# Bias rows added at the evacuation, near products ordered across quarters, loads reordered

### What does this kernel compute?

```python
OFFSETS = sorted(set(range(0, 33)) | {48, 64, 96, 128, 192})   # D=128, H=16 heads of 8
x = layernorm(x)                       # xn, the input of both blocks
# attention block on xn
h = _ln(xn, ln1_g, ln1_b)
q, k, v = split(h @ qkv_w + qkv_b, 3)
scores[..., i] = (q * shift(k, OFFSETS[i])).sum(-1) * scale + pos_bias[i]   # -inf where token < offset
alpha = softmax(scores)                # over the 38 offsets
out = sum_i alpha[..., i] * shift(v, OFFSETS[i])
attn_out = out * sigmoid(h @ gate_w + gate_b) @ out_w + out_b
x1 = xn + attn_out
attn = x1 + gelu(_ln(x1, ln2_g, ln2_b) @ fc1_w + fc1_b) @ fc2_w + fc2_b
# mixture of 8 experts on xn, top 2 of a softmax router
gu = einsum('th,ehf->tef', xn, gate_up) + gate_up_bias
glu = min(gu[:I], 7) * sigmoid(1.702 * min(gu[:I], 7))
down = einsum('tei,eih->teh', (clip(gu[I:], -7, 7) + 1) * glu, down_proj) + down_bias
y = x + attn + (down weighted by the router's top two)
```

### What was edited?

The matmuls that put the bias rows of q and k into PSUM go, with their split row and ones. The rows come instead as broadcast columns of the gate weights' load; VectorE adds the bias of k (zeros for v) as it copies the far keys and values out of PSUM (ScalarE copied them before), and GpSimd adds the scaled bias of q in a further operation. The band of the first block comes ready from the host, so VectorE's small correction goes; its load is larger (256 KB, 144 KB before) and stands behind the first weights in SyncE's queue, not in ScalarE's. The loads of `down`, its bias, `out_w` and `fc1` are issued behind the six shifts, `fc2` behind the router weights, `xt` ahead of the second half of the experts' weights. Both `keys_values` precede `logits`; near products alternate between the two blocks (quarters of the output's partitions) of a bank; `maxima_to_tokens` follows `near_values(3)`; GpSimd does the second far product after the masked maxima.

```diff
 # sync
                 sp.dma_start(xo[:], x_own).then_inc(S["xo_in"], 16)
                 sp.dma_start(wa[:], w_first).then_inc(S["wa_in"], 16)
+                sp.dma_start(ca[:], first_consts).then_inc(S["ca_in"], 16)
+                sp.dma_start(wgr[:, 0:3 * D], w_gate).then_inc(S["wg_in"], 16)
                 sp.dma_start(wr[:], router).then_inc(S["wr_in"], 16)
-                sp.dma_start(wg[:], w_gate).then_inc(S["wg_in"], 16)
                 sp.dma_start(cl[:], late_consts).then_inc(S["cl_in"], 16)
                 sp.dma_start(gu[:, 0:half, :], gate_up[:, 0:half, :]).then_inc(S["gu_in0"], 16)
+                sp.dma_start(xt_sb[:], xt).then_inc(S["xt_in"], 16)
                 sp.dma_start(gu[:, half:, :], gate_up[:, half:, :]).then_inc(S["gu_in1"], 16)
-                sp.dma_start(down_sb[:], down).then_inc(S["down_in"], 16)
-                sp.dma_start(db[:], down_bias).then_inc(S["db_in"], 16)
-                sp.dma_start(xt_sb[:], xt).then_inc(S["xt_in"], 16)
-                sp.dma_start(outw[:], out_w).then_inc(S["outw_in"], 16)
-                sp.dma_start(fc1_sb[:], fc1).then_inc(S["fc1_in"], 16)
-                sp.dma_start(fc2_sb[:], fc2).then_inc(S["fc2_in"], 16)
...
+                sp.dma_start(down_sb[:], down).then_inc(S["down_in"], 16)
+                sp.dma_start(db[:], down_bias).then_inc(S["db_in"], 16)
+                sp.dma_start(outw[:], out_w).then_inc(S["outw_in"], 16)
+                sp.dma_start(fc1_sb[:], fc1).then_inc(S["fc1_in"], 16)
...
+                sp.dma_start(fc2_sb[:], fc2).then_inc(S["fc2_in"], 16)
 # gpsimd
-                pool.wait_ge(S["row_hi"], 1)
-                pool.wait_ge(S["bias_zero"], 1)
-                P.tensor_tensor(bias_row[32:33, :], row_raw[:], bias_row[0:1, :].bitcast(fp32), ALU.subtract
-                                ).then_inc(S["bias_done"], 1)
-                pool.wait_ge(S["bias_done"], 1)
...
+                pool.wait_ge(S["wg_in"], 16)
+                link(P.tensor_scalar(q_row_s[:], q_row, SCALE, None, ALU.mult))
...
-                for t in range(OWN_TILES):
-                    far_scores(t)
+                pool.wait_ge(S["q_copied"], 1)
+                P.tensor_tensor(q_tok[:], q_tok[:], q_row_s[:].unsqueeze(1).to_broadcast([128, OWN_TILES, D]), ALU.add
+                                ).then_inc(S["qtok_done"], 1)
+                far_scores(0)
...
                                 ).then_inc(S["nmask_done"], 1)
+                far_scores(1)
 # scalar
-                far_evac(0)
                 q_masked(0)
                 act.wait_ge(S["logit_sh"], 1)
                 A.activation(logit[:], logit[:], ACT.Exp).then_inc(S["logit_exp"], 1)
-                far_evac(1)
 # vector
-                V.tensor_tensor(sc[0][:, 0, :, 0:BLOCK], sc[0][:, 0, :, 0:BLOCK],
-                                ca[:, A_START:A_START + BLOCK].unsqueeze(1).to_broadcast([128, HG, BLOCK]), ALU.add
-                                ).then_inc(S["start_done"], 1)
+                def far_evac(p):
+                    dve.wait_ge(S["far_ps"], p + 1)
+                    V.tensor_tensor(kvf[:, 8 * p:8 * p + 5:4].rearrange("p s k n -> p s (k n)"),
+                                    bank(B_FAR[p]).rearrange("p (s n) -> p s n", s=2),
+                                    kv_row.unsqueeze(1).to_broadcast([128, 2, 2 * D]), ALU.add).then_inc(S["far_ev"], 1)
+
+                dve.wait_ge(S["wg_in"], 16)
+                dve.wait_ge(S["row_zero"], 1)
+                far_evac(0)
+                far_evac(1)
 # tensor
-                    add_row(bank(B_FAR[p]).rearrange("p (i n) -> p i n", i=2)[:, :, 0:D], D)
...
-                    add_row(bank(B_GATE, OWN, 2 * OWN).rearrange("p (t n) -> p t n", t=OWN_TILES), 0)
...
-                    for s in range(SC_BLOCKS * b, SC_BLOCKS * b + SC_BLOCKS):
-                        g, t = s % 4, s // 4
-                        for hg in range(HG):
-                            for half in range(2):
+                    for hg in range(HG):
+                        for half in range(2):
+                            for s in range(SC_BLOCKS * b, SC_BLOCKS * b + SC_BLOCKS):
+                                g, t = s % 4, s // 4
...
-                pe.wait_ge(S["bias_done"], 1)
                 keys_values(0)
+                keys_values(1)
                 logits()
-                keys_values(1)
...
-                maxima_to_tokens()
                 near_values(2)
                 near_values(3)
+                maxima_to_tokens()
```

More of the change, by code:

```diff
@@ L42 @@
 X_ID = OWN_TILES * D
-A_BAND, A_START = 0, HG * WINDOW
-N_A = A_START + BLOCK
+A_FIRST, A_BAND = 0, HG * WINDOW
+N_A = A_BAND + HG * WINDOW
 C_G1, C_B1, C_G2, C_B2, C_BQ, C_BK, C_BV, C_BG, C_OB, C_F2B = range(10)
@@ L59, with build @@
 N_L = C_OBR + D
-def build(nc, x_own, x_halo, xt, first_consts, w_first, w_gate, late_consts, row, router, gate_up, down, down_bias, fc1, fc2, out_w, out, w_rows):
-    fp32, fp32r = mybir.dt.float32, mybir.dt.float32r
+def build(nc, x_own, x_halo, xt, first_consts, w_first, w_gate, late_consts, router, gate_up, down, down_bias, fc1, fc2, out_w, out, w_rows):
+    fp32 = mybir.dt.float32
     ALU, ACT, AX = mybir.AluOpType, mybir.ActivationFunctionType, mybir.AxisListType
@@ L77, in build @@
         ca = sb("ca", [128, N_A])
-        row_raw = sb("row_raw", [1, 2 * D])
+        q_row_s = sb("q_row_s", [128, D])
         wa = sb("wa", [128, 3 * D + N_C])
-        wg = sb("wg", [128, D])
+        wgr = sb("wgr", [128, 4 * D])
         cl = sb("cl", [128, N_L])
@@ L90, in build @@
         cb = wa[:, 3 * D:]
+        wg, q_row, kv_row = wgr[:, 0:D], wgr[:, D:2 * D], wgr[:, 2 * D:4 * D]
         out_bias = sb("out_bias", [128, 1])
@@ L98, in build @@
         gate_bias = sb("gate_bias", [128, 1])
-        bias_row = sb("bias_row", [40, 2 * D], fp32r)
-        ones = sb("ones", [40, 128], fp32r)
         stats = sb("stats", [128, TILES, 6])
@@ L175, in build @@
         N_TOK = bank(B_NTOK, 0, OWN_TILES * HEADS).rearrange("p (t n) -> p t n", t=OWN_TILES)
-        names = ("xo_in xh_in wa_in wg_in cl_in warm_done opened band_done start_done kbd_dve kbd_act ca_in row_in wr_in gu_in0 gu_in1 down_in db_in fc1_in fc2_in outw_in xt_in stored "
-                 "dve_chain pool_chain consts_done bias_zero kbd_zero zeroed row_hi bias_done stats_done aggr_done "
+        names = ("xo_in xh_in wa_in wg_in cl_in warm_done opened band_done kbd_dve kbd_act ca_in wr_in gu_in0 gu_in1 down_in db_in fc1_in fc2_in outw_in xt_in stored "
+                 "dve_chain pool_chain consts_done row_zero kbd_zero zeroed stats_done aggr_done "
                  "sd1_done sd0_done sdh_done inv1_done inv0_done invh_done rs_done z_done xn_done z_tr xn_tr h_own h_halo xnt_done q_ps k_ps qtok_ps logits_ps "
-                 "qm_dve qm_act qtok_done gate_tanh gate_done logit_rd logit_sh logit_exp equal_done greater_done logit_sum rank_done w_done sc_ps near_max near_sh "
+                 "qm_dve qm_act q_copied qtok_done gate_tanh gate_done logit_rd logit_sh logit_exp equal_done greater_done logit_sum rank_done w_done sc_ps near_max near_sh "
                  "near_exp nmask_done probt_done v_ps v_done far_ps far_ev far_shift far_bias far_prod sfar_sum sfar_done ntok_ps expo_sh expo_done "
@@ L238, in link @@
                     pool.wait_ge(S["pool_chain"], chain[0])
-                pool.dma_start(row_raw[:], row).then_inc(S["row_in"], 16)
-                P.memset(bias_row[:].bitcast(fp32), 0.0).then_inc(S["bias_zero"], 1)
-                P.memset(ones[:].bitcast(fp32), 1.0)
+                P.memset(wgr[:, 3 * D:], 0.0).then_inc(S["row_zero"], 1)
                 P.memset(kbd[:], 0.0).then_inc(S["kbd_zero"], 1)
@@ L352, in _ @@
                 act.dma_start(xh[:], x_halo).then_inc(S["xh_in"], 16)
-                act.dma_start(ca[:], first_consts).then_inc(S["ca_in"], 16)
                 act.wait_ge(S["warm_done"], 1)
@@ L362, in band_out @@
                         act.wait_ge(S["far_ev"], b - 1)
-                    A.copy(sc[b].rearrange("p s g w -> p s (g w)"), ca[:, A_BAND:A_BAND + HG * WINDOW].unsqueeze(
-                        1).to_broadcast([128, SC_BLOCKS, HG * WINDOW])).then_inc(S["band_done"], 1)
+                    band = ca[:, A_BAND:A_BAND + HG * WINDOW].unsqueeze(1).to_broadcast([128, SC_BLOCKS, HG * WINDOW])
+                    if b == 0:
+                        band = ca[:].rearrange("p (s n) -> p s n", s=SC_BLOCKS)
+                    A.copy(sc[b].rearrange("p s g w -> p s (g w)"), band).then_inc(S["band_done"], 1)
                 own, halo = slice(TILES - OWN_TILES, TILES), slice(0, TILES - OWN_TILES)
@@ L379, in _ @@
                 A.activation(scratch[:, 1:2], warm[:, 0:1], ACT.Exp)
-                act.wait_ge(S["bias_zero"], 1)
-                act.wait_ge(S["row_in"], 16)
-                A.copy(bias_row[0:1, :], row_raw[:]).then_inc(S["row_hi"], 1)
                 act.wait_ge(S["ca_in"], 16)
@@ L393, in _ @@
                 band_out(1)
```

(34 more changed lines are left out.)

### What did one profiled run look like?

How to read it: one execution, slowest core, us unless ns; L and a number is a source line. 1 busy time by engine, 2 the same in 40 slices (tenths; PEclk the granted TensorE clock), 3 DMA queues, 4 the chain that set the end, 5 groups by cost and what they waited for, 6 DMA issues and landing times.

```text
span 46.5 us, 1045 instructions; the slowest of 8 cores (45.2 to 46.5 us)
## 1 busy us (share of the span) xinstructions
PE 38.9 (84%) x363; PEld 27.4 (59%) x363; DVE 32.2 (69%) x91; ACT 28.7 (62%) x62; POOL 26.2 (56%) x47
## 2 busy tenths in 40 slices
PE   0999999479999999879967999996998837999900
PEld 0332247168885968479827986654782504989800
DVE  2006969784639989984397989999999999504220
ACT  0570359999599692998060089999397494391000
POOL 1990065499377981007999969870969665330000
PEclk9999999999999999999999999999999999999999
DMA  0389999989997999500001669200000000000011
GB/s 0 38 303 93 237 210 157 144 226 367 408 393 252 208 219 216 118 22 7 7 0 42 162 226 416 78 0 0 0 0 7 0 0 0 0 0 14 0 57 56
DMA packets 3654, 5.44 MB, mean 117 GB/s; under 512 B 560, under 2 KB 2752, under 8 KB 3648
## 3 DMA queue, kind: packets, MB, share of 16 engines
q1 hardware_dynamic: 3184, 5.02, 41.1%
q10 hardware_dynamic: 432, 0.34, 2.7%
q0 software_dynamic: 32, 0.00, 0.0%
HBM read 4.31 MB, written 0.14 MB: 96 GB/s over the span
## 4 chain that ended last, share of the span: by engine, by line
PE 32%; DVE 26%; DMA 9%; issue 8%; SPq 7%; POOL 6%; ACT 6%; POOLq 0%; DVEq 0%; ACTq 0%
PE ps L752 10%; DMA kvf<-kvf 9%; PE ps L792 5%; SPq L212 4%; PE ps L951 4%; DVE sfar L633 4%; PE ps L960 4%; POOL prod L305 3%; DVE th L589 3%; PE ps L860 3%; SPq L214 3%; DVE ofar L671 3%; DVE z L723 2%; PE ps L847 2%; DVE prod L651 2%
## 5 line engine op out<-in xcount | busy, mean ns | idle before, releaser
L323 POOL TENSOR_TENSOR act_w<-th,w_rep 128x256 f32<-128x256 f32 x8 | 6.2, 785 | 3.7 <-DVE th L589 3.7
L847 PE MATMUL ps<-xn_t,gu 128*128 128x256 f32 x32 | 8.2, 392 | 0.0
L847 PEld LDWEIGHTS ps<-xn_t,gu 128*128 128x128 f32 x32 | 5.7, 189 | 1.0 <-issue 0.3
L752 PE MATMUL ps<-warm 128*128 128x512 bf16 x12 | 5.0, 589 | 1.2 <-DVE warm L497 1.2
L430 ACT ACTIVATE up<-ps,up_bias 128x256 f32<-128x256 f32 x8 | 3.9, 493 | 2.3 <-PE ps L847 2.3
L305 POOL TENSOR_TENSOR prod<-q_tok,kvf 128x640 f32<-128x640 f32 x2 | 3.0, 1544 | 3.6 <-DMA kvf<-kvf 3.6
L860 PE MATMUL ps<-act_w,down_sb 128*128 128x256 f32 x16 | 4.7, 399 | 0.3 <-POOL act_w L323 0.2
L888 PE MATMUL ps<-vbd,prob_t 128*32 128x36 f32 x128 | 3.9, 199 | 0.5 <-ACT vbd L438 0.5
L589 DVE SCALAR_TENSOR_TENSOR th<-th,up 128x256 f32<-128x256 f32 x8 | 4.1, 546 | 0.1
L888 PEld LDWEIGHTS ps<-vbd,prob_t 128*32 128x32 f32 x128 | 3.7, 112 | 0.8 <-ACT vbd L438 0.8
L813 PE MATMUL ps<-kbd,qm 128*128 128x256 f32 x16 | 3.8, 379 | 0.0
(11 more groups left out here) (143 smaller groups left out, 85.2 us busy)
## 6 DMA issues: line engine op xcount, KB each, us to landing
gu<-in_gate_up SPq DMA_DIRECT2D x2, 512.0 KB, 9.4
w_rep<-w_rows SPq DMA_DIRECT2D x2, 512.0 KB, 5.7
kvf<-kvf SPq DMA_DIRECT2D x3, 192.0 KB, 3.9
down_sb<-in_down SPq DMA_DIRECT2D x1, 512.0 KB, 10.6
fc_sb<-in_fc SPq DMA_DIRECT2D x2, 256.0 KB, 8.4
wa<-in_w_first SPq DMA_DIRECT2D x1, 211.0 KB, 4.8
cl<-in_late_consts SPq DMA_DIRECT2D x1, 196.0 KB, 6.7
xo<-in_x_own SPq DMA_DIRECT2D x1, 192.0 KB, 3.0
```

The lines of the kernel that those rows point to most:

```text
L323: P.tensor_tensor(act_w[:, e, :], th[:, e, :], w_rep[:, e, :], ALU.mult).then_inc(S["act_done"], 1)
L752: last = E.matmul(bank(b), warm[:, 0:128], warm[:], start=True, stop=True, skip_group_check=True)
L847: last = E.matmul(bank(B_GU[e % len(B_GU)], OWN * half, OWN * half + OWN), gu[:, e, INNER * half:INNER * half + INNER], xn_t[:], start=Tru ...
```

### What were the times without the change?

| what | value |
| --- | --- |
| time, median of 2 runs | 48.4 us (48.35 to 48.44) |
| the profiled execution, its time | 48.29 us |
| its span on the slowest core (all: 45.2 to 46.5) | 46.5 us |
| busy: TensorE 38.9, VectorE 32.2, ScalarE 28.7, GpSimd 26.2 us | 84%, 69%, 62%, 56% |
| chain that ended last: TensorE 32%, VectorE 26%, DMA 9%, SyncE's queue 7% | |
| VectorE reading a 128x512 bank (largest near score) | 682 ns each |
| near values on TensorE, 128 products | 3.9 us |
| TensorE, input products of two experts (timeline, 21.99 us) | 1.99 us |
| TensorE, one bias product (timeline, 9.56, 11.28 and 14.80 us) | 0.38 us |
| GpSimd, sum of two 128x256 tiles (timeline, 15.07 us) | 0.73 us |
| shifting loads, issue to landing | 3.8 to 4.2 us |
| granted TensorE clock on this core | 1.0 throughout |

### What was expected?

The far keys' chain was taken to set the end, with TensorE's near values and maxima limiting the gain. From 48.4 us, a middle gain of 1.4 us (0.85, or another 1.0 more) gave 47.0 us, range 46.1 to 48.0.

### Did it help?

New time over old: 0.953, so faster.

The changed kernel takes 46.32 us (median of 11 runs) where the kernel before takes 48.62 us (10 runs): ratio 0.953, 95% interval 0.948 to 0.958, a gain of 2.3 us. Some executions of every kernel fall in a slower state, which the medians still hold and the ratios leave out. The profiled execution took 46.28 us, with spans of 43.4 to 44.4 us (before: 45.2 to 46.5).

The account below looks back on a forecast made before the run.

Parts of the forecast that it names:

- the end hangs on the far keys through the joint maximum: Far keys' loads: the last, issued at 16.82 us, lands 4.20 us later; the maximum over near and far scores at 26.16 follows.
- the stages behind it shift as a whole: Everything after the maximum over near and far scores: moves earlier by the full 1.4 us, 48.4 to 47.0 us.
- the last shift's issue near 15.3 us and its landing near 17.8: Loads shifting the far keys, SyncE's queue: with weights behind them, the last lands near 17.8 us instead of 21.02, 3 us.
- the last copy of the far keys out of PSUM: Far-key copies moved to VectorE, about 0.68 us each: the last expected at about 11.8 us in place of 13.3.
- these 3 us: Earlier landing of the last far-key load, near 17.8 us instead of 21.02; most was not expected to reach the end.
- near values and, behind them, the maxima would hold TensorE until 25.3 us: TensorE: near values from about 19.0 us, then 1.96, 1.99, 1.91 and 0.4 give 25.3 against 26.16, gaining 0.85 us.
- the near products got a quarter shorter: TensorE's near products: taking the quarters in turn might make them a quarter shorter, gaining another 1.0 us.
- the middle, 1.4 us: Whole kernel: gain taken between 0.85 us and that plus another 1.0 us from shorter near products.
- VectorE, given the two copies, would hold the gain under 1 us: VectorE, nearly full from 14 to 21 us, gets 1.4 us of work added; this may keep the gain under 1 us.
- The rival it named: TensorE's near values no earlier or faster: maxima end at 27.1 us, total 49.3 us; slower by over 2% had chance 0.05.

### Why was the prediction right, and short by almost one microsecond?

The main cause is the loads' order, and it pays in full only together with a TensorE that no longer stands idle for the bias row. Before, the six loads that shift the far keys stood in SyncE's queue behind 1.1 MB of late weights, and the last landed 4.2 us after its issue, so that GpSimd waited up to 3.6 us for them. Behind fewer bytes the last one lands 2.5 us after its issue and GpSimd does not wait. With the late weights put back ahead of the shifts and all else of the change kept, the kernel took 49.7 us instead of 46.3, and was 1.4% slower than before. That difference is more than the order alone is worth: the change also puts 384 KB more of other loads into this queue ahead of the shifts. On 61 of 72 cores TensorE's clock fell as well; what that adds to the time is not shown.

The prediction was 47.0 us in a range of 46.1 to 48.0; measured was 46.3. The gain forecast was 1.4 us, the one measured 2.3 us. Point by point:

- It said that the end hangs on the far keys through the joint maximum, and that the stages behind it shift as a whole. Right: 18.05 us from there to the last result in both traces.
- It put the last shift's issue near 15.3 us and its landing near 17.8. Measured were 15.7 and 18.2, on a core whose input came 0.66 us later; the last copy of the far keys out of PSUM, forecast to end near 11.8, ended at 12.2. Right.
- It said that most of these 3 us would not arrive, since the near values and, behind them, the maxima would hold TensorE until 25.3 us, or 1.0 us less if the near products got a quarter shorter; it took the middle, 1.4 us. This is the term that was mis-sized. Taking the quarters in turn made 64 near products 42% shorter (1.14 us instead of 1.96), the maxima were there by 23.7 us, and TensorE no longer set the joint maximum. With the old order of these products, VectorE waited 1.2 us for the maxima and the kernel took 47.25 us, close to the 47.55 that the sum gives with no shortening (48.4 - 0.85), so the path was right and the size of this one term was off. With the maxima also back in their old place it took 46.1 us: the two moves on TensorE cancel, and the near products' new order put alone into the kernel before brought nothing (ratio 0.9985).
- It feared that VectorE, given the two copies, would hold the gain under 1 us. VectorE does set the pace now, but 19.6 us after its first norm, where the slowest core took 22.35 us before.
- It read one core's trace and so missed what removing the bias row does for the slowest of eight. In the kernel before, 42 of 320 cores (40 executions) had a mean granted clock under 0.97. On the core of that kernel whose trace shows such a fall, TensorE waited 0.86 us for that row, and 2.5 us after the wait the clock fell to 0.50 for 3.3 us. It reached the joint maximum as late (22.2 us after its first norm) as the core whose shifts landed last (22.35 us). Hence either cure alone did little: the order of the loads alone gave a ratio of 0.989 (0.978 to 1.000), and for two warming products of TensorE ahead of the wait, alone, no gain is shown. Both together gave 0.9675 (0.961 to 0.975), or 1.6 of the 2.3 us. The other 0.7 us goes with what still sets the changed kernel apart: no bias products and no wait, and the far copies on VectorE. It reaches the joint maximum 19.6 to 19.9 us after the first norm, against 20.6 to 21.3 with both cures. Which of these parts saves how much was not tried one by one.
- The rival it named, near values that start no earlier and get no faster (49.3 us), did not come about: they began 0.9 us earlier (19.22 us for 20.10) and got faster.

### What carries over to other kernels?

A load issued early can still land late: count the bytes that stand ahead of it in its queue, and put behind it what is needed later. Where the slowest of several cores is the metric, compare one stretch of work over all cores; here it varied by 1.8 us for the same work, and two causes, late loads and a fallen clock, each made some core late, so that curing one of them showed almost nothing. An order on one engine that only makes room for another move should be priced together with that move.

### What did the runs show of the hardware?

Products of 32 output rows that alternate between two quarters of the output's partitions overlap better than products that stay in one: 64 took 1.14 us instead of 1.96, though each by itself lasted 200 ns in both. The Trainium skill, page "TensorE: Matmul & The Clock Gate", section "Part 3: Packing small matmuls — row/col tiling", says that small products placed in different column groups run at the same time, and gives 2.38 times for three tiles of 512 columns; this trace agrees in kind, with two groups and 36 columns it has 1.96 / 1.14 = 1.7.

The granted clock fell to half on cores where TensorE had been working almost without a break, but for a wait of 0.86 us. On the four cores whose traces show it (of three kernels that keep the bias row) it fell 2.2 to 2.5 us after the end of that wait, while TensorE was busy, and stayed at 0.50 for about 3.3 us. By the mean clock it happened on 42 of 320 cores of the kernel before; these were not traced, so at which point it fell there is not known. Two products of 512 columns put into the wait, of which 0.4 us was left, kept the mean clock above 0.97 on 80 of 80 cores.

The length of the wait alone does not decide it. In the changed kernel TensorE waits 0.83 us for ScalarE near 26 to 27 us on all eight cores and the clock stays at 1.0; in the same kernel with the late weights ahead of the shifts, where TensorE stood for 1.0 to 2.7 us behind the late far keys, the clock fell on five of the eight cores profiled, two of them with no single wait above 1.31 us, and stayed up on the other three, whose longest waits were 1.29 to 1.35 us; the mean was under 0.97 on 61 of 72. In the kernel before with nothing but the near products' new order one core lost the clock at 26 us, behind a wait of 1.8 us. What decides it on a given core is not shown.
